# Fourth layer's f16 pairs through a plain tile and GpSimd, weight split on other engines, norm scales made in the next layer

**Trace summary.** The page is one execution under the profiler, slowest core; times in us unless marked ns, Lnnn a source line. Parts: engine busy times, 40 slices in busy tenths (PEclk is TensorE's granted clock), DMA queues, the critical chain, the costliest instruction groups (busy, mean ns, idle before and its releaser), DMA issues. The chain is left out here.

```text
span 2732.4 us, 36650 instructions
## 1 busy us (share of the span) xinstructions
PE 2215.1 (81%) x12594; PEld 1256.6 (46%) x12606; DVE 1738.8 (64%) x5051; ACT 1137.6 (42%) x2038; POOL 259.5 (9%) x281
## 2 busy tenths in 40 slices
PE   5665031399895889898998788699999999999988
PEld 3443031365444435354544556344444666644436
DVE  5666898694698775656565587666545544444437
ACT  2222000016673434343443566576444444444436
POOL 0000020000191000000101000143111000000000
PEclk9999975699996899999998899899999999999999
DMA  6000010000000000000000213200000000000003
GB/s 224 1 1 1 0 43 20 1 1 1 1 1 1 26 1 1 1 1 1 1 1 1 87 62 109 93 0 16 0 0 29 3 0 0 16 1 0 0 0 124
DMA packets 20823, 59.24 MB, mean 22 GB/s; under 512 B 3731, under 2 KB 12819, under 8 KB 16339
## 3 DMA queue, kind: packets, MB, share of 16 engines
q1 hardware_dynamic: 18582, 49.22, 5.2%
q0 software_dynamic: 2112, 8.39, 0.9%
HBM read 42.89 MB, written 14.71 MB: 21 GB/s over the span
## 5 line engine op out<-in xcount | busy, mean ns | idle before, releaser
L2120 ACT ACTIVATE gate<-ps,lstm_bias,lstm_scale 128x512 f32<-128x512 f32 (+1 forms) x504 | 353.1, 723 | 374.2 <-PE ps L2086 352.9
L2086 PE MATMUL ps<-state,wh 128*128 128x512 f16 (+1 forms) x1728 | 322.4, 346 | 0.0
L2075 PE MATMUL ps<-T,wx 128*128 x1392 | 304.4, 377 | 0.5 <-ACTq L2128 0.5
L2075 PE MATMUL ps<-T,wx_first 128*128 x1632 | 282.4, 331 | 17.7 <-ACTq L2109 13.1
L2086 PEld LDWEIGHTS ps<-state,wh 128*128 128x128 f16 x1728 | 168.8, 98 | 147.9
L2154 DVE TENSOR_TENSOR gate<-gate 128x512 f32<-128x512 f32 (+1 forms) x72 | 44.0, 611 | 293.4 <-ACT gate L2120 285.3
L2185 POOL COPY T<-state 128x512 f16 (+1 forms) x144 | 122.4, 913 | 1064.6 <-DVE state L2169 1064.6
L2075 PEld LDWEIGHTS ps<-T,wx_first 128*128 128x128 f16 x1632 | 156.7, 96 | 140.7 <-issue 25.8
L2075 PEld LDWEIGHTS ps<-T,wx 128*128 128x128 f16 x1392 | 133.1, 96 | 168.5 <-issue 1.0
L2167 DVE SCALAR_TENSOR_TENSOR gate<-gate 128x512 f32<-128x512 f32 (+1 forms) x144 | 102.2, 710 | 95.3 <-ACT gate L2130 95.3
L416 PE MATMUL ps<-tab,big 64*64 64x64 f32 x12 | 2.8, 339 | 161.9 <-DVE big L684 161.9
(11 more groups left out here) (481 smaller groups left out, 4014.5 us busy)
## 6 DMA issues: line engine op xcount, KB each, us to landing
split_raw<-in_l_split SPq DMA_DIRECT2D x14, 1024.0 KB, 4.9
X<-in_x POOLq DMA_DIRECT2D x4, 2048.0 KB, 23.3
x_turned<-in_x_t SPq DMA_DIRECT2D x4, 2048.0 KB, 18.4
out<-end_done SPq DMA_DIRECT2D x16, 512.0 KB, 2.9
split<-split_halves SPq DMA_DIRECT2D x6, 1024.0 KB, 4.7
wh<-split SPq DMA_DIRECT2D x3, 1024.0 KB, 4.8
wx<-split SPq DMA_DIRECT2D x2, 1024.0 KB, 6.1
l_w<-in_l_w SPq DMA_DIRECT2D x2, 512.0 KB, 10.8
```

Of the source, the lines that this page charges most:

```text
L2075: mm = pe.matmul(bank, w_x[:, a, k, col:col + P], x, start=k == 0 and a + b == 0, stop=t == 0 and k == 1 and a == 1)
L2086: mm = pe.matmul(gate_bank(c, q), w_h[:, a, k, col:col + P], state[last][:, b, k, 0:C], start=False, stop=k == 1 and a == 1)
L2120: ins = nc.scalar.activation(gate[c][q][:, 0:C], ps[:, (c * 4 + q) * 512:(c * 4 + q) * 512 + C], ACT.Tanh if q == 2 else ACT.Sigmoid, bias ...
```

**Starting point.**

- median of 3 runs: 2732.92 us (2732.82 to 2733.97)
- the profiled execution's own time: 2734.24 us
- its span: 2732.4 us
- granted TensorE clock, mean: 0.933
- TensorE busy: 2215.1 us (81%)
- VectorE busy: 1738.8 us (64%)
- ScalarE busy: 1137.6 us (42%)
- GpSimd busy: 259.5 us (9%)
- fourth layer's head: from about 1510 to 1749 us

**Task.**

```python
x = _layernorm(x + _L0_gnn_ref(x, adj, ...), axis=-1)   # spectral filter: U relu(U^T x W1 + b1) W2
x = _layernorm(x + _L1_gnn_ref(x, adj, ...), axis=-1)   # A_hat x, W1, batch norm, relu, W2, batch norm
x = _layernorm(x + _L2_gnn_ref(x, ..., adj, src, dst), axis=-1)   # graph attention
x = _layernorm(x + _L3_gnn_ref(x, adj, ...), axis=-1)   # two products, then four LSTMs
...
# head of the fourth layer
h = jax.nn.relu(jnp.einsum('ts,bsh->bth', adj, x @ Wg0 + bg0))
h = jax.nn.relu(jnp.einsum('ts,bsh->bth', adj, h @ Wg1 + bg1))
```

**Patch.** In the fourth layer's head both halves of a group are written into one of two plain tiles of words (`both`), and GpSimd moves the words into T, as 32-bit integers. VectorE writes the low halves in one instruction instead of two. The second layer's weights are split by ScalarE (high halves, in the first stage at level 4) and VectorE (low halves, at the start of the filter); their tiles are given back after the second layer. The separate norm blocks are gone: the next stage's VectorE and ScalarE begin with their work. In the third layer's block the same three lines are added as in the second's (not shown).

```diff
--- before.py
+++ after.py
@@ -116,6 +116,11 @@
 
     sem.clear = clear
     return sb, sem
+
+
+def second_layer(m):
+
+    return ("l1_w1", m.l1_w1, m.scales[:, 1:2]), ("l1_w2", m.l1_w2, m.scales[:, 2:3])
 
 
 def spectral_basis(nc, m, io):
@@ -261,12 +266,6 @@
                 link(ts(w["l1_g"][:, 0:4], w["l1_g"][:, 0:4], hid_s, None, ALU.mult))
                 link(ts(w["l1_be"][:, 0:4], w["l1_be"][:, 0:4], hid_s, None, ALU.mult))
                 link(ts(m.bd_hat[:, :], m.bd_hat[:, :], agg_s, None, ALU.mult))
-                for name, halves, scale in (("l1_w1", m.l1_w1, w1_s), ("l1_w2", m.l1_w2, w2_s)):
-                    raw = first[name].rearrange("p k m -> p (k m)")
-                    high, low = (halves[:, s, :, :].rearrange("p k m -> p (k m)") for s in range(2))
-                    link(ts(raw, raw, scale, None, ALU.mult))
-                    link(pool.tensor_copy(high, raw))
-                    link(tt(low, raw, high, ALU.subtract))
 
             @block.scalar
             def _(act):
@@ -307,6 +306,10 @@
                         act.activation(norms[:, 6:8], found[:, 0:2], ACT.Sqrt)
                         act.wait_ge(over_rows_out, 2)
                         act.activation(norms[:, 0:6], ps[:, 3584 + 2 * P:3584 + 2 * P + 6], ACT.Sqrt).then_inc(norms_out, 1)
+                    if l == 4:
+                        act.wait_ge(scales_in, 1)
+                        for name, halves, scale in second_layer(m):
+                            act.activation(halves[:, 0, :, :], m.first[name], ACT.Copy, scale=scale)
                     for g in projected[l]:
                         act.wait_ge(xw_out, g + 1)
                         act.copy(m.xw[:, g * G:(g + 1) * G, :], ps[:, 3584:4096].rearrange("p (t h) -> p t h", t=G))\
@@ -762,32 +765,26 @@
     return ins
 
 
-def layer_norm(nc, m, tag):
-
-
-    with ExitStack() as ctx:
-        sb, sem = scope(nc, ctx)
-        var, root, corr = (sb(f"{tag}_{k}", [P, TILES]) for k in ("var", "root", "corr"))
-        inv, shift = m.norm_scale, m.norm_shift
-        step, turns = sem(f"{tag}_step"), sem(f"{tag}_turns")
-        var_in, root_out, scales_out = sem(f"{tag}_var_in"), sem(f"{tag}_root_out"), sem(f"{tag}_scales_out")
-        with nc.Block() as block:
-
-            @block.vector
-            def _(dve):
-                link = Chain(dve, step, turns).link
-                nc.vector.tensor_scalar(var[:, :], m.mv[:, :, 1], EPS, None, ALU.add).then_inc(var_in, 1)
-                dve.wait_ge(root_out, 1)
-                inverse_root(nc, link, inv[:, :], root[:, :], var[:, :], corr[:, :])
-                nc.vector.scalar_tensor_tensor(shift[:, :], m.mv[:, :, 0], -1.0, inv[:, :], ALU.mult, ALU.mult)\
-                    .then_inc(scales_out, 1)
-                dve.wait_ge(scales_out, 1)
-
-            @block.scalar
-            def _(act):
-                act.wait_ge(var_in, 1)
-                nc.scalar.activation(root[:, :], var[:, :], ACT.Sqrt).then_inc(root_out, 1)
-        sem.clear()
+class LayerNorm:
+
+
+    def __init__(self, nc, m, sb, sem, tag):
+        self.nc, self.m = nc, m
+        self.var, self.root, self.corr = (sb(f"{tag}_{k}", [P, TILES]) for k in ("var", "root", "corr"))
+        self.var_in, self.root_out, self.scales_in = (sem(f"{tag}_{k}") for k in ("var_in", "root_out", "scales_in"))
+        self.step, self.turns = sem(f"{tag}_step"), sem(f"{tag}_turns")
+
+    def scales(self, dve):
+        inv, shift = self.m.norm_scale[:, :], self.m.norm_shift[:, :]
+        dve.tensor_scalar(self.var[:, :], self.m.mv[:, :, 1], EPS, None, ALU.add).then_inc(self.var_in, 1)
+        dve.wait_ge(self.root_out, 1)
+        inverse_root(self.nc, Chain(dve, self.step, self.turns).link, inv, self.root[:, :], self.var[:, :], self.corr[:, :])
+        dve.scalar_tensor_tensor(shift, self.m.mv[:, :, 0], -1.0, inv, ALU.mult, ALU.mult).then_inc(self.scales_in, 1)
+
+    def roots(self, act):
+        act.wait_ge(self.var_in, 1)
+        act.activation(self.root[:, :], self.var[:, :], ACT.Sqrt).then_inc(self.root_out, 1)
+        act.wait_ge(self.scales_in, 1)
 
 
 def load_rows(m, io, pool):
@@ -906,6 +903,11 @@
         dve.scalar_tensor_tensor(low, raw, scale, high, ALU.mult, ALU.subtract).then_inc(self.halves_in, 1)
 
 
+def pairs_by_nodes(t):
+
+    return t[:, :, :].bitcast(I32).rearrange("p k (b n t) -> p k b n t", b=2, t=TILES)
+
+
 def halves_by_nodes(t):
 
     return t[:, :, :].bitcast(F16).rearrange("p k (b n t s) -> p k b n t s", b=2, t=TILES, s=2)
@@ -926,6 +928,7 @@
         w = {k: sb(f"last_{k}", [P] + shape)[(slice(None),) * (1 + len(shape))] for k, shape in LAST_WEIGHTS.items()}
         w1, w2 = w["l3_w0"], w["l3_w1"]
         scaled_b1 = sb("l3_scaled_b1", [P, D])
+        both = [sb(f"l3_both{s}", [P, 2 * GR]) for s in range(2)]
         agg = sb("l3_agg", [P, 2, GR])
         pre = sb("l3_pre", [P, 2, GR])
         hid = sb("l3_hid", [P, heads, GR])
@@ -936,14 +939,24 @@
             sem(f"l3_{k}") for k in ("a_out", "agg_in", "b_out", "pre_in", "hid_in", "c_out", "mid_in",
                                      "d_out", "d_used", "normed"))
         ones_in, sums_out, sums_in = sem("l3_ones_in"), sem("l3_sums_out"), sem("l3_sums_in")
-        weights_in, high_in, scaled_in = sem("l3_weights_in"), sem("l3_high_in"), sem("l3_scaled_in")
+        weights_in, high_in, scaled_in, moved = (sem(f"l3_{k}") for k in ("weights_in", "high_in", "scaled_in", "moved"))
         step, turns = sem("l3_step"), sem("l3_turns")
+        previous = LayerNorm(nc, m, sb, sem, "n2")
         split = WeightSplit(m, io, sb, sem)
 
-        def kept(i, s):
-            return halves_by_nodes(m.T)[:, :, :, :, i * G:(i + 1) * G, s].rearrange("p k b n t -> p k t (b n)")
+        def result_half(i, s):
+            return both[i % 2][:, :].bitcast(F16).rearrange("p (r s) -> p r s", s=2)[:, :, s]
 
         with nc.Block() as block:
+
+            @block.gpsimd
+            def _(pool):
+                for i in range(GROUPS):
+                    pool.wait_ge(d_used, i + 1)
+                    pool.tensor_copy(pairs_by_nodes(m.T)[:, :, :, :, i * G:(i + 1) * G].rearrange("p k b n t -> p k t (b n)"),
+                                     both[i % 2][:, :].bitcast(I32).rearrange("p (k t r) -> p k t r", k=2, t=G))\
+                        .then_inc(moved, 1)
+                pool.wait_ge(moved, GROUPS)
 
             @block.sync
             def _(sp):
@@ -1029,9 +1042,11 @@
 
                 def result(i):
                     act.wait_ge(d_out, i + 1)
-                    act.activation(kept(i, 0), chunked(D_PS).rearrange("p k (t r) -> p k t r", t=G), ACT.Relu)\
-                        .then_inc(high_in, 1)
-
+                    if i > 1:
+                        act.wait_ge(moved, i - 1)
+                    act.activation(result_half(i, 0), D_PS, ACT.Relu).then_inc(high_in, 1)
+
+                previous.roots(act)
                 for i in range(3):
                     norm(i)
                 copy_agg(0)
@@ -1048,6 +1063,7 @@
             @block.vector
             def _(dve):
                 link = Chain(dve, step, turns).link
+                previous.scales(dve)
                 dve.memset(ones[:, :], 1.0).then_inc(ones_in, 1)
                 dve.wait_ge(sums_out, 1)
                 dve.tensor_copy(sums[:, :], D_PS[:, 0:P]).then_inc(sums_in, 1)
@@ -1077,11 +1093,8 @@
 
                 def result_rest(i):
                     dve.wait_ge(high_in, i + 1)
-                    for k in range(2):
-                        ins = dve.scalar_tensor_tensor(
-                            kept(i, 1)[:, k, :, :], D_PS[:, k * GR:(k + 1) * GR].rearrange("p (t r) -> p t r", t=G), 0.0,
-                            kept(i, 0)[:, k, :, :], ALU.max, ALU.subtract)
-                    ins.then_inc(d_used, 1)
+                    dve.scalar_tensor_tensor(result_half(i, 1), D_PS, 0.0, result_half(i, 0), ALU.max, ALU.subtract)\
+                        .then_inc(d_used, 1)
 
                 bias_1(0)
                 dve.wait_ge(scaled_in, 1)
@@ -1163,6 +1176,9 @@
 
             @block.vector
             def _(dve):
+                for name, halves, scale in second_layer(m):
+                    dve.scalar_tensor_tensor(halves[:, 1, :, :], m.first[name], scale, halves[:, 0, :, :],
+                                             ALU.mult, ALU.subtract)
                 dve.wait_ge(m.x_in, 64)
 
                 def bias_2(i):
...
@@ -1229,6 +1245,7 @@
             sem(f"l1_{k}") for k in ("bn_in", "turned", "added", "stat_in", "mv_in"))
         var_in, root_out, scales_in = (sem(f"l1_{k}") for k in ("var_in", "root_out", "scales_in"))
         step, turns = sem("l1_step"), sem("l1_turns")
+        previous = LayerNorm(nc, m, sb, sem, "n0")
 
         def before(i, h):
             return kept[:, i, h, :] if i < LAST else B_PS[h]
...
@@ -2313,25 +2335,24 @@
         m.mv = m.sb("mv", [P, TILES, 2])
```

(28 more changed lines are left out.)

**Forecast.** The prediction took alternating ScalarE and VectorE scattered writes as the bound before, TensorE at 11.0 us per group after. Terms 34 + 4 + 4 - 1 = about 41 us less gave 2691 us, between 2681 and 2704 us.

**After the run.** Run time went down by 2.4%.

The kernel after took 2667.14 us (median of 4 runs, 2666.62 to 2669.05) against 2733.16 us before on the same chip: ratio 0.9759, 95% interval 0.9742 to 0.9776. It is 66.0 us faster. The profiled execution has a span of 2665.4 us.

What follows compares the result with a forecast made beforehand.

Steps and rivals of the forecast that it cites:

- the regular groups of the fourth layer's head: Fourth layer's two products: plain writes, about 2.9 us in place of 9.9, save 34 us over 15 groups.
- its tail: End of the fourth layer's head: only the last GpSimd move counts, and the tail shrinks by 2 to 6 us.
- the norm blocks: Three norm stages folded into the next layers: one block boundary removed each, 1.49 us in the one shown, 4 to 5 us.
- the weight split: Split leaves GpSimd, two VectorE passes at the filter's head: 0 to 3 us lost, 1 us in the sum.
- TensorE is now the limit: Fourth layer's two products: the alternating ScalarE and VectorE chain falls to some 6.5 us, leaving TensorE's 11.0 us as limit.
- TensorE's work = period less idle time = 11.0 us: Fourth layer's group: 13.27 us less TensorE's idle 2.26 us gives its work, 11.0 us.
- 15 intervals of 2.26 us: Fourth layer's two products: TensorE's idle 2.26 us per group is saved over 15 groups, 34 us.
- The move by GpSimd: Fourth layer's words moved into T: 5 us in all even at twice its copies' cost, fits under 11 us.
- The weight split on GpSimd held nobody up: Second layer's weight split: on GpSimd it delayed no one, so taking it away was given no gain.
- 0 to 3 us lost: Weight split off GpSimd: two passes of about 1.5 us on VectorE in the filter lose this much.
- The two VectorE passes that the forecast feared: Head of VectorE's work in the filter: two weight split passes of about 1.5 us, 0 to 3 us lost.
- the idle engine as a part of the remedy: Fourth layer's head: GpSimd moves the words, at up to 5 us within TensorE's 11 us, with two buffers.

Runs made afterwards that it cites:

- the pairs alone: Kernel before with only the fourth layer's halves written to a plain tile and their words moved by GpSimd: 2682.84 us, ratio 0.9821 to the kernel before.

**Why the forecast had the direction right and the size wrong.**

The forecast was about 42 us less, 34 from the regular groups of the fourth layer's head, 4 from its tail, 4 from the norm blocks, less 1 for the weight split. Measured were 66.0 us less. Two terms carry most of the miss, about 13 us in the groups and about 8 us in the weight split.

**The main cause of the gain, as forecast, is the fourth layer's head.** Before, ScalarE's and VectorE's 16-bit writes into T at places 64 words apart took 4.71 and 5.17 us per group, one after the other, ahead of the bias passes that TensorE needed; a group took 13.27 us. After, they are two plain passes of 1.30 us each, and in the regular groups TensorE never waits: 10.46 us. With this part alone put into the kernel before, the time fell by 49.9 us, and the stage, from its first mix to the LSTMs' first product, from 237.0 to 185.7 us. That TensorE is now the limit was also forecast, and shown: making one of its four products twice, 1.79 us more work per group, lengthened the group by 1.79 us and the kernel by 28.4 us.

**The first step that failed is the term "TensorE's work = period less idle time = 11.0 us".** Measured, it is 10.46 us. The spans that the profile gives to blocks of products run past the next block's start (the ends of products are modelled): in the kernel after the four blocks of a group show 3.60 + 1.95 + 1.95 + 3.62 = 11.12 us, while they start 3.43, 1.79, 1.78 and 3.46 us apart, 10.46 together. So where TensorE waits, the end of the block before covers a part of the idle time. What a group could lose was 13.27 - 10.46 = 2.81 us and not 2.26. Over the 14 regular intervals 39.7 us came back, where the forecast's 2.26 us each make 31.6.

**The last interval was priced like the others.** The forecast counted 15 intervals of 2.26 us, and the last of them is another case. It fell by 7.5 us, from 14.84 to 7.33. Before, there was no mix or product of a next group to fill TensorE's time while VectorE's last bias pass stood behind a scattered write (timeline of the kernel before):

```profile
1725.91 5.17 DVE L1081 SCALAR_TENSOR_TENSOR T<-ps,T 128x512 f16<-128x512 f32 x2 [2.16 <-ACT T L1032]
...
1730.67 1.46 DVE L1074 SCALAR_TENSOR_TENSOR l_mid<-ps,scales,l_scaled_b 128x1024 f32<-128x1024 f32 x1
...
1732.18 3.79 PE L998 MATMUL ps<-bd_adj,l_mid 128*128 128x128 f32 x16 [7.15 <-DVE l_mid L1074]
```

In the kernel after the wait of 7.15 us is 1.38 us:

```profile
1671.01 2.05 PE L1011 MATMUL ps<-bd_adj,l_mid 128*128 128x128 f32 x16 [1.38 <-DVE l_mid L1090]
```

The tail proper, from the last write of high halves to the LSTMs, fell from 13.05 to 9.57 us, by 3.5 us, inside the 2 to 6 us forecast. The move by GpSimd, allowed up to 5 us, took 1.97 us.

**"The weight split on GpSimd held nobody up" was wrong.** The forecast gave no row for it. No engine waited for the split's result, but GpSimd's wide passes stalled VectorE, along whose chain the first stage runs. The trace of the kernel before has it (timeline, GpSimd and VectorE):

```profile
394.26 2.85 POOL L267 TENSOR_SCALAR l_w<-l_w,scales 128x1024 f32<-128x1024 f32 x1
...
398.30 2.13 POOL L269 TENSOR_TENSOR l_w_halves<-l_w,l_w_halves 128x1024 f16<-128x1024 f32 x1
...
404.56 2.13 POOL L269 TENSOR_TENSOR l_w_halves<-l_w,l_w_halves 128x1024 f16<-128x1024 f32 x1
```

```profile
394.49 0.88 DVE L622 TENSOR_TENSOR col<-col 64x1 f32<-64x1 f32 x1
...
398.44 2.04 DVE L643 TENSOR_SCALAR big<-big,col 64x64 f32<-64x64 f32 x1
...
404.59 2.18 DVE L660 CUSTOM_DVE_ANT_0 big<-big 64x64 f32<-64x64 f32 x1
```

The one at 398.44 us takes 0.25 us in the kernel after:

```profile
396.30 0.25 DVE L646 TENSOR_SCALAR big<-big,col 64x64 f32<-64x64 f32 x1
```

Moving the split alone gave 6.9 us (the first stage 8.3 us shorter in its trace); six GpSimd passes into scratch, put into the kernel after, took 7.8 us back. So the forecast's 0 to 3 us lost were 7 us gained. The price is not fixed: the same six passes put VectorE's chain 8.0 us behind in the trace of the kernel before and 6.4 us in those with the pairs alone or the norm blocks alone changed, where they met other instructions of the chain. The two VectorE passes that the forecast feared, 2.48 us in all at the head of the filter, ran while VectorE waited for the first products. From the filter's first product to its end it took 79.0 us before, 79.4 with the split alone moved and 78.5 in the kernel after, so they cost half a microsecond at most.

The Trainium skill, SBUF — State Buffer, section "SBUF: two separate sides", calls the port pair that VectorE and GpSimd share "an exclusive lock, not a bandwidth split": of a GpSimd instruction and a VectorE instruction that needs the pair (in a mode that uses both ports, or with two inputs in SBUF), the one that starts first has it for its whole instruction. The trace agrees for the GpSimd passes of 2.13 us, with VectorE instructions of 2.0 and 2.2 us that end with the pass. It does not for the passes of 2.85 us: the VectorE instruction at 394.49 us took 0.88 us in place of 0.09 but ended 1.7 us before the pass did, and the ten behind it took their usual time beside the same pass.

**The norm blocks were sized about right.** Forecast 4 to 5 us; alone they gave 5.9 us. In the kernel after the three transitions between layers are 1.1, 3.1 and 1.0 us shorter. The extra 2 us of the second lie in the loads of the attention stage, which start before the scales are made and used to start behind them.

**2.2 us came with the state of TensorE's clock.** In the kernel before, the fourth layer's head began at a granted clock of 0.50 for its first 7 us (1.2 GHz) and had 0.89 in the next 11; in the kernel after it was 0.74 and then 1.00 (2.4 GHz). TensorE had waited 10.1 us ahead of the stage before and 8.9 us after. The instructions of the start are the same. The kernel with the weight split alone moved, which leaves that stage as it was, began with 0.79 and 1.00 and had the fast start as well, 20.8 us against 23.0; the one with the norm blocks alone changed had it too, with 0.72 and 1.00; the one with the pairs alone had the slow one. Each kernel has one profiled execution, so whether these parts of the change bring the fast start or the execution does is open.

The three parts, each alone, gave 49.9 + 6.9 + 5.9 = 62.7 us of the 66.0. The other 3.3 us are not attributed. The 2.2 us of the clock can't simply be added, since the traces of two of the three parts hold them already. The kernel before alone varied from 2730.0 to 2734.7 us, in part because its first stage costs 1.6 us more or less by where the GpSimd passes meet VectorE's chain.

**GpSimd was not needed for the move.** The forecast took the idle engine as a part of the remedy. With VectorE moving the same words, behind its bias passes, one move took 1.38 us, groups still came every 10.46 us, and the kernel took 2670.23 us, 3.1 us more than with GpSimd. What made the old writes slow was the 16-bit element at a scattered place: 1024 of them took ScalarE 4.72 us in T and 1.31 us in a plain tile, where they lie 4 bytes apart, and 1024 scattered words took VectorE 1.38 us. ScalarE was not tried with scattered words, so for it the width alone is not shown.

**What to carry to other kernels.**

When two narrow halves share a word at a scattered place, try to put them together in a plain tile and scatter the words; ask about the width of the element before asking for another engine. Take an engine's work per round from start to start of its blocks where no wait stands between them, not from period less idle time, above all on TensorE. Price the first and the last round by themselves. An engine whose result nobody awaits can still cost time: beside each wide GpSimd pass, look whether a small VectorE instruction has become as long as the pass.

**What the hardware showed that was not expected.**

- Scattered accesses 256 bytes apart on VectorE: 1.38 us for 1024 words written, 2.83 us for 512 halves read and written, so about four times as much per element. The Trainium skill, SBUF — State Buffer, section "Door 1: The DMA port swizzle (why `[64,N]` ≈ `[32,N]`)", says that each access that crosses to a new 16-byte line pays a penalty. Both kinds do so here, and VectorE's words paid almost none, 1.38 against 1.28 us, so for them the measurement decides against it; for halves the trace agrees. GpSimd took 1.97 us for its 1024 scattered words, and no run has the same copy on GpSimd into a plain place, so a penalty there is open.
- GpSimd passes of 128x1024 stalled VectorE instructions on single columns (64x1) too, for 0.9 to 1.0 us, but not all of them: the pass of 2.85 us at 394 us let ten others through. Which kinds are stalled was not tried.
- The head's first products ran at a granted clock of 0.50 or of 0.71 to 0.79 in different kernels with the same instructions in the stage, worth 2.2 us.
